# First feed-forward stage as a skewed pipeline of eight tile pairs, with more of its work on ScalarE

## The edit

The 16 tiles are taken as eight pairs, two neighbouring tiles of one sequence. Twelve steps are written out, without a loop; in step s pair s enters, and pairs s-1 to s-4 are at later points of the work. Buffers exist twice, for even and odd pairs. The weights of the up, query and gate products stay as they were, but a matmul of the up or query product covers both tiles. The gate of the output is multiplied into copies of the down and expert weights on GpSimd, once for each sequence, and GpSimd also clears the value tile. Normalizing and modulating are done by ScalarE, with a scale and a bias per partition, and so are two of the casts of the split; the third part is written by a subtraction. The keys of the second tile of a pair go to partitions 64 to 127, so that queries and keys of a pair make 640 columns. The removed lines are those of the function above; cut here are allocations, semaphores and some guards of buffers.

```diff
 NG = 8
 HD = 8
 PARTS = 3
...
+PAIRS = NT // 2
+PER_B = PAIRS // B
+ROW = 5 * P
 def ffn0_phase(nc, A, sh, sem):
...
+        down_b = [sb(f"f0_down_b{b}", [P, KT, DIM]) for b in range(B)]
+        exp_b = [sb(f"f0_exp_b{b}", [P, KT, DIM]) for b in range(B)]
...
+        parts = sb("qk_parts", [P, PAIRS, PARTS, ROW], BF16)
...
+        turned = {k: ctx.enter_context(nc.psum_tensor(f"f0_t{k}", [P, 512], F32)) for k in "ab"}
+        up_ps = ctx.enter_context(nc.psum_tensor("f0_u", [P, 512], F32))
+        de_ps = [ctx.enter_context(nc.psum_tensor(f"f0_de{t}", [P, 512], F32)) for t in range(2)]
+        q_ps = ctx.enter_context(nc.psum_tensor("f0_q", [P, 512], F32))
+        k_ps = ctx.enter_context(nc.psum_tensor("f0_k", [P, 512], F32))
+        lv_ps = ctx.enter_context(nc.psum_tensor("f0_lv", [P, 512], F32))
...
+        ident = sh.masks[:, 0:P]
+        def batch(p):
+            return p // PER_B
+        def chunk(p, t):
+            return 2 * (p % PER_B) + t
+        def rows(p, t):
+            return sh.x[:, chunk(p, t), batch(p), :]
...
         @block.sync
...
                 sp.dma_start(dst, src).then_inc(loaded, 16)
...
+            for p in range(PAIRS):
+                b, at = batch(p), batch(p) * T + chunk(p, 0) * P
+                sp.wait_ge(first_sb, p + 1)
+                sp.wait_ge(mid_sb, p + 1)
+                sp.wait_ge(last_sb, p + 1)
+                for ct in range(2):
+                    sp.dma_start(sh.scratch[:, ct * P:(ct + 1) * P, at:at + 2 * P].rearrange("i p t -> p i t"),
+                                 parts[:, p, :, ct * 2 * P:(ct + 1) * 2 * P]).then_inc(stored, 16)
+                for t in range(2):
+                    sp.dma_start(sh.scratch[:, 2 * P:2 * P + 64, at + t * P:at + (t + 1) * P].rearrange("i p t -> p i t"),
+                                 parts[64 * t:64 * (t + 1), p, :, 4 * P:5 * P]).then_inc(stored, 16)
+            sp.wait_ge(stored, 16 * 4 * PAIRS)
         @block.vector
         def _(dve):
...
+            def statistics(k, p, done, n):
+                q = p % 2
+                for t in range(2):
+                    dve.wait_ge(done, n + t + 1)
+                    if p >= 2:
...
+                    dve.bn_stats(stats[k][q][t][:], rows(p, t)).then_inc(st[k], 1)
+                for t in range(2):
+                    wait_apart(dve, sh, st[k], 2 * p + t + 1)
+                    if p >= 2:
...
+                    dve.bn_aggr(mean_var[k][q][:, t, :], stats[k][q][t][:]).then_inc(mv[k], 1)
+            def residual(p):
+                q = p % 2
+                for t in range(2):
+                    dve.tensor_tensor(yg[q][t][:], sh.y[:, chunk(p, t), batch(p), :], sh.gate[:, 0, 0, batch(p), :], ALU.mult).then_inc(gated, 1)
+                for t in range(2):
+                    dve.wait_ge(gated, 2 * p + t + 1)
+                    dve.tensor_tensor(rows(p, t), rows(p, t), yg[q][t][:], ALU.add).then_inc(x1, 1)
+                statistics("a", p, x1, 2 * p)
+            def choose(p):
+                q = p % 2
+                wait_apart(dve, sh, lg, p + 1)
+                for t in range(2):
+                    dve.max(top[q][:, t, :], logits[q][:, t, :]).then_inc(tops, 1)
+                dve.wait_ge(tops, 2 * p + 2)
+                if p >= 2:
+                    dve.wait_ge(ex, p - 1)
+                dve.tensor_tensor(gap[q][:], top[q][:, :, 1:2], top[q][:, :, 0:1], ALU.subtract).then_inc(gaps, 1)
+            def weigh(p):
+                q = p % 2
+                dve.wait_ge(ex, p + 1)
+                dve.tensor_scalar(r1[q][:], gap_e[q][:], 1.0, None, ALU.add).then_inc(rt, 1)
+                wait_apart(dve, sh, rt, 4 * p + 1)
+                dve.reciprocal(r1[q][:], r1[q][:]).then_inc(rt, 1)
+                dve.wait_ge(rt, 4 * p + 2)
+                dve.tensor_tensor(route[q][:], gap_e[q][:], r1[q][:], ALU.mult).then_inc(rt, 1)
+                dve.wait_ge(rt, 4 * p + 3)
+                dve.tensor_tensor(route[q][:], route[q][:], r1[q][:], ALU.add).then_inc(rt, 1)
+            def mixture(p):
+                q = p % 2
+                dve.wait_ge(rt, 4 * p + 4)
+                for t in range(2):
+                    dve.wait_ge(mm_de, 2 * p + t + 1)
+                    dve.scalar_tensor_tensor(tmp[q][t][:], de_ps[t][:, 256:512], route[q][:, t:t + 1], rows(p, t),
                                              ALU.mult, ALU.add).then_inc(moe, 1)
...
+                    dve.wait_ge(moe, 2 * p + t + 1)
+                    dve.tensor_tensor(rows(p, t), tmp[q][t][:], de_ps[t][:, 0:256], ALU.add).then_inc(x2, 1)
+                statistics("b", p, x2, 2 * p)
+            def values(p):
+                dve.wait_ge(mm_v, p + 1)
+                if p == 0:
+                    dve.wait_ge(v_one, 1)
+                at = batch(p) * CH + chunk(p, 0)
+                dve.tensor_tensor(sh.v_aug[:, at:at + 2, :, 0:HD], lv_ps[:, 256:384].rearrange("p (a g d) -> p a g d", a=2, g=NG),
+                                  b_v[:].rearrange("p (g d) -> p g d", g=NG).unsqueeze(1).to_broadcast([P, 2, NG, HD]), ALU.add).then_inc(v_sb, 1)
+            def remainder(p):
+                dve.wait_ge(first_sb, p + 1)
+                dve.tensor_tensor(qk[p % 2][:], qk[p % 2][:], parts[:, p, 0, :], ALU.subtract).then_inc(rest, 1)
+            def last_part(p):
+                dve.wait_ge(mid_sb, p + 1)
+                dve.tensor_tensor(parts[:, p, 2, :], qk[p % 2][:], parts[:, p, 1, :], ALU.subtract).then_inc(last_sb, 1)
+            dve.wait_ge(loaded, 176)
+            for s in range(PAIRS + 4):
+                if tail(s, 0):
+                    residual(s)
+                if tail(s, 4):
+                    remainder(s - 4)
+                if tail(s, 2):
+                    mixture(s - 2)
+                if tail(s, 4):
+                    last_part(s - 4)
+                if tail(s, 1):
+                    choose(s - 1)
+                    weigh(s - 1)
+                if tail(s, 3):
+                    values(s - 3)
...
         @block.gpsimd
...
+            def spread(k, p):
+                q = p % 2
+                pool.wait_ge(mv[k], 2 * p + 2)
...
+                pool.tensor_tensor(rstd[k][q][:], mean_var[k][q][:, :, 1], sh.pw[:, 1:2].to_broadcast([P, 2]), ALU.add).then_inc(var[k], 1)
+                pool.tensor_tensor(shift[k][q][:], mean_var[k][q][:, :, 0], minus[:], ALU.mult).then_inc(neg[k], 1)
+                pool.wait_ge(var[k], p + 1)
+                pool.tensor_tensor(rstd[k][q][:], rstd[k][q][:], sh.pw[:, 0:1].to_broadcast([P, 2]), ALU.pow).then_inc(pw[k], 1)
+                pool.wait_ge(pw[k], p + 1)
+                pool.wait_ge(neg[k], p + 1)
+                pool.tensor_tensor(shift[k][q][:], shift[k][q][:], rstd[k][q][:], ALU.mult).then_inc(sft[k], 1)
+            def scale(b):
+                for dst, src in ((down_b[b], w_down), (exp_b[b], w_exp)):
+                    pool.tensor_tensor(dst[:], src[:], sh.gate[:, 0, 1, b, :].unsqueeze(1).to_broadcast([P, KT, DIM]), ALU.mult).then_inc(fold, 1)
...
+            for s in range(PAIRS + 2):
+                if tail(s, 0):
+                    spread("a", s)
+                if s == 0:
+                    pool.wait_ge(loaded, 176)
+                    scale(0)
+                    pool.memset(sh.v_aug[:], 0.0).then_inc(vinit, 1)
+                    pool.wait_ge(vinit, 2)
+                    pool.memset(sh.v_aug[:, :, :, HD:HD + 1], 1.0).then_inc(v_one, 1)
+                if s == 1:
+                    for b in range(1, B):
+                        scale(b)
+                if tail(s, 2):
+                    spread("b", s - 2)
         @block.scalar
         def _(act):
...
+            def norm(k, p):
+                q = p % 2
+                act.wait_ge(sft[k], p + 1)
+                if p >= 2:
+                    act.wait_ge(trn[k], p - 1)
+                for t in range(2):
+                    ins = act.activation(normed[k][q][:, t, :], rows(p, t), ACT.Identity, scale=rstd[k][q][:, t:t + 1],
+                                         bias=shift[k][q][:, t:t + 1])
+                ins.then_inc(nrm[k], 1)
+            def modulate(k, p, layer, half_of_layer, reader):
+                q, b = p % 2, batch(p)
+                act.wait_ge(trn[k], p + 1)
+                if p >= 2:
+                    for s, v in reader:
+                        act.wait_ge(s, v)
+                for c in range(KT):
+                    ins = act.activation(h[k][q][:, c, :], turned[k][:, c * 256:(c + 1) * 256], ACT.Identity,
+                                         scale=sh.mod[:, layer, 3 * half_of_layer + 1, c, b:b + 1],
+                                         bias=sh.mod[:, layer, 3 * half_of_layer, c, b:b + 1])
+                ins.then_inc(hid[k], 1)
+            def logits_out(p):
+                q = p % 2
+                act.wait_ge(lg_ps, p + 1)
+                if p >= 2:
+                    act.wait_ge(tops, 2 * (p - 1))
```

(256 more changed lines are left out.)

4 lines of the change are left out of this document (removed).

## The computation

```python
x = x + ga * attention_0                       # first layer
h = layernorm(x) * (1 + cb) + sb
logits = h @ W_gate.T                          # 8 experts
rw = softmax(top_k(logits, 2))
shared_out = relu(h @ W_up.T) @ W_down.T
expert_out = h @ W_expert
x = x + gb * (shared_out + sum(rw) * expert_out)
h = layernorm(x) * (1 + ca1) + sa1             # second layer
q = h @ Wq + bq                                # 256 columns
k = h @ Wk + bk                                # 64 columns
v = h @ Wv + bv                                # 64 columns
```

## Where the time went without the edit

| | before |
|---|---|
| time, median of 3 | 4306.17 us |
| lowest, highest | 4306.15, 4310.77 us |
| the profiled execution's own time | 4314.4 us |
| its span | 4312.6 us |
| TensorE matmul busy | 3955.9 us (92%) |
| VectorE busy | 3379.6 us (78%) |
| ScalarE busy | 3000.0 us (70%) |
| GpSimd busy | 998.7 us (23%) |
| mean granted TensorE clock | 0.953 |

### Profiler output for the unedited kernel

One profiled execution on the slowest core, in us unless ns is written; L12 is line 12 of the kernel. 1 busy time (PEld: TensorE's weight loads), 2 busy tenths in 40 slices (PEclk: granted clock), 3 DMA queues, 4 the chain that ended last, 5 costly groups with the idle time before them and its releaser, 6 DMA issues. The chain is left out here.

```text
span 4312.6 us, 97405 instructions
## 1 busy us (share of the span) xinstructions
PE 3955.9 (92%) x29300; PEld 2214.5 (51%) x29300; DVE 3379.6 (78%) x7312; ACT 3000.0 (70%) x9812; POOL 998.7 (23%) x1600
## 2 busy tenths in 40 slices
PE   5699999999999999999999999965599999996999
PEld 4366666666666666666666666654223223232455
DVE  4788888888888888888888888845688778782333
ACT  0588888888888888888888888831077667674211
POOL 1133333333333333333333333311000000000211
PEclk7899999999999999999999999976699999998999
DMA  2110111110110101101111111000110000001000
GB/s 77 38 36 25 35 30 30 35 34 30 35 30 30 35 25 39 35 25 35 30 30 37 33 30 35 25 12 19 32 15 16 17 17 21 16 8 45 5 5 10
DMA packets 146521, 120.11 MB, mean 28 GB/s; under 512 B 55873, under 2 KB 122945, under 8 KB 146002
## 3 DMA queue, kind: packets, MB, share of 16 engines
q1 hardware_dynamic: 146386, 118.45, 9.6%
HBM read 74.45 MB, written 6.29 MB: 19 GB/s over the span
## 5 line engine op out<-in xcount | busy, mean ns | idle before, releaser
L1783 ACT ACTIVATE probs<-s_ps 128x512 f32<-128x512 f32 x1024 | 556.6, 598 | 288.1 <-PE s_ps L1717 281.9
L1855 DVE TENSOR_REDUCE row_max<-m_ps 128x1 f32<-128x1024 f32 x512 | 607.6, 1216 | 112.0 <-PE m_ps L1706 112.0
L1002 DVE SCALAR_TENSOR_TENSOR conv<-raw,taps,conv 128x512 f32<-128x512 f32 x768 | 550.3, 745 | 0.0
L1239 POOL TENSOR_TENSOR gated<-o,z_silu 128x512 f32<-128x512 f32 x128 | 162.3, 1268 | 1604.0 <-DVE o L1109 1591.2
L540 PE MATMUL bank<-h_res,w_qkv 128*128 (+1 forms) x1024 | 510.5, 622 | 11.7 <-DMA w_qkv<-in_L_attn_W_qkvz 8.8
L1058 DVE COPY_PREDICATED z_neg<-block_masks_sb,bank 128x512 f32<-128x512 int32 x512 | 374.5, 732 | 145.2 <-PE bank L618 135.3
L879 ACT ACTIVATE r_blk<-bank 32x128 f32<-32x128 f32 x1536 | 405.4, 264 | 13.4
L1717 PE MATMUL s_ps<-q_rows,k_rows 99*128 99x512 bf16 x1024 | 317.5, 387 | 34.8 <-issue 20.9
L1706 PE MATMUL m_ps<-k_rows,q_rows 96*128 96x512 bf16 x1024 | 286.6, 396 | 42.0 <-DMA k_rows<-ones_row 30.1
L1717 PEld LDWEIGHTS s_ps<-q_rows,k_rows 99*128 99x128 bf16 x1024 | 98.8, 97 | 359.2 <-ACT probs L1783 224.1
L715 PE MATMUL bank<-w_out,o_t 128*128 (+1 forms) x1024 | 277.8, 394 | 0.8 <-ACT o_t L928 0.8
(11 more groups left out here) (263 smaller groups left out, 8646.6 us busy)
## 6 DMA issues: line engine op xcount, KB each, us to landing
h_in<-h_res SPq DMA_DIRECT2D x128, 256.0 KB, 2.6
decay<-gate_sums SPq DMA_DIRECT2D x128, 256.0 KB, 3.4
q_rows<-qk_rows SPq DMA_DIRECT2D x288, 32.0 KB
w_qkv<-in_L_attn_W_qkvz SPq DMA_DIRECT2D x16, 512.0 KB, 3.7
w_z<-in_L_attn_W_qkvz SPq DMA_DIRECT2D x16, 256.0 KB, 2.8
w_out<-in_L_attn_W_out SPq DMA_DIRECT2D x16, 256.0 KB, 3.3
wmod<-in_L_wmod SPq DMA_DIRECT2D x2, 1536.0 KB, 8.1
qk_rows<-qk_parts SPq DMA_DIRECT2D x16, 192.0 KB, 2.2
```

What stands on the lines that cost most here:

```text
L1002: dve.scalar_tensor_tensor(conv[j][:, a], src, w, conv[j][:, a], ALU.mult, ALU.add).then_inc(dve_conv, 1)
L1783: act.activation(probs[slot % 2][:, h, :], ring(u, p, ("s", slot, h))[:], ACT.Exp, scale=float(HD) ** -0.5).then_inc(exp, 1)
L1855: dve.tensor_reduce(row_max[hq][:, t % 16:t % 16 + 1], m_ps[t % 2][:], AX.X, ALU.max).then_inc(red, 1)
```

## On the chip

The edit saved 2.5% of the run time.

| | before | after |
|---|---|---|
| time, median | 4306.31 us | 4198.31 us |
| lowest, highest | 4306.15, 4310.77 us | 4194.71, 4202.13 us |
| span of the profiled execution | 4312.6 us | 4200.3 us |
| stage: last result of the first attention to first load of the second | 225.5 us | 121.7 us |

The change made the program faster by 108.0 us: ratio 0.9747, 95% interval 0.973 to 0.9764. 103.8 us of the 112.3 us between the two profiled spans lie in the stage.

The account below looks back on a forecast made before the run. The order of work, not an engine, limited the stage; TensorE would become the limit. Steps of 98 us, fill 27 and drain 23 make 148 against 213, removing about 64 us: 4242 us, between 4222 and 4266.

Parts of the forecast that it names:

- the limit moves to TensorE, and its clock rises: In the stage's skewed steps: TensorE becomes the limit at 12.0 us per pair, and being busier is granted a higher clock.
- the time of a step, 14 us: One skewed step of the stage, semaphore gaps included, takes 14 us instead of 27 per pair.
- 12.0 us of TensorE work: TensorE per pair: 16 matmuls of 256 columns at 394 ns and 20 narrower ones or transposes at up to 285 ns.
- instead of 98: Seven steps between the first and last contraction of the stage take 98 us.
- the fill, 27 us: Start of the stage's pipeline: about 27 us, GpSimd's weight scaling and clearing of the value tile among it.
- The drain, 23 us: End of the stage's pipeline, closing with evict, split and store: about 23 us.
- The sum: Whole stage: steps, fill and drain take 148 us against 213 for four rounds, removing about 64 us.
- The way to end slower: Stage: in-order queues lock steps, TensorE stays at half clock, twelve steps take 228 us, giving about 4321 us; slower 0.03.
- VectorE was booked too high: Work per pair in the stage: VectorE about 9.2 us, ScalarE about 7.5 us.

## Review

### Why the gain was larger than predicted

**The main cause** is the skewed order. In the kernel before, each round of four tiles did every operation for all its tiles before the next one, so TensorE waited twice in each round for tiles to be normalized, 88.7 us in all with the 16.6 us at the start of the stage, and the mean granted clock was 0.69. With eight pairs in five skewed positions it always has work of another pair: the stage fell from 225.5 to 121.7 us. With the old order put back and everything else of the change kept, the program took 4273.6 us instead of 4198.3, and the stage 193.6 us: 71.9 of the 103.8 us go with the order, about 12 of them (an estimate, not run) because the pairs of a round then share PSUM banks. The remaining 31.9 us come from the rest of the change, which was not taken apart within the old order: work on ScalarE, 64 records per pair instead of 80, the gate folded into weights, no loop. The skew over the operations of the kernel before was not run either, so the two shares hold in this order of putting them back.

**Right: the limit moves to TensorE, and its clock rises.** In the steady part TensorE is busy for 60.00 of 60 us at a granted clock of 1.00. Adding four matmuls per pair made a full step 1.73 us longer; adding 1.77 us of VectorE work per pair left it at 10.31 us.

**Wrong: the time of a step, 14 us.** It was summed from 12.0 us of TensorE work and 2 us for semaphore gaps. A full step took 10.31 us, and TensorE had no gaps in it: the larger half of the error is the allowance for gaps, on an engine that had become the limit.

The 12.0 us had two errors that partly cancelled, so that the sum was nearer than its working. It counted 36 matmuls and transposes per pair, where a float32 matmul leaves two records and a pair has 64; and it took for each the mean duration of one record (394 and 285 ns). Records overlap, and the mean says how long one is under way, not how far apart they start. The 16 wide matmuls were booked at 6.3 us and take 7.08 of the 10.31 us from start to start; the 20 narrow ones and transposes were booked at 5.7 us and take 3.23, the eight key records among them 0.60. The distance stood in the trace of the kernel before, where groups of four records of 256 columns start 0.86 us apart, 216 ns per record, as they do now:

```profile
2888.09 1.03 PE L1526 MATMUL f_a<-f_exp,f_ha 128*128 128x256 f32 x4
2888.95 1.03 PE L1524 MATMUL f_a<-f_down,f_relu 128*128 128x256 f32 x4
```

Busy time over count, in the two rows that gave 394 and 285 ns, is closer too: 278.1 us over 1,024 records and 218.3 us over 4,096 are 272 and 53 ns, and 32 records at each make 10.4 us, though the single values are off (the measured means are 221 and 101 ns). From the first contraction (the expert and down products) to the last, 72.6 us passed instead of 98: 25.4 us of the error.

**Wrong: the fill, 27 us.** It took 13.9 us, from the first residual product at 2866.6 to the first contraction at 2880.5 us. The work on GpSimd that was counted into it was hidden: the clearing of the value tile (3.51 us) and the scaling of the second sequence's weights (1.27 us each) ran while TensorE worked on the first pair; ScalarE waited 4.0 us for GpSimd, once. That is 13.1 us of the error. The drain, 23 us, took 24.7.

**The sum.** 13.9 + 72.6 + 24.7 = 111.2 us instead of 148, against 214.9 us before instead of 213: 103.7 us rather than 65. The medians lie 108.0 us apart. The two profiled executions lie 112.3 us apart, and most of what the stage leaves of that, 7.6 us, is a shorter second attention (last section), which the forecast did not have.

**The way to end slower did not occur.** It had the in-order queues lock the steps to each other and TensorE stay at half clock. The granted clock was 0.50 until 2880 us, then 0.99 and 0.83, and 1.00 from 2900 us on.

**VectorE was booked too high**, without effect on the sum. In the four full steps from 2901.99 to 2943.23 us it is busy for 30.05 us and ScalarE for 29.33, so 7.5 and 7.3 us per step, where 9.2 and 7.5 were booked. The move to ScalarE is worth 21.8 us: with normalizing, modulating and two casts back on VectorE, the skewed kernel took 4220.1 us, at 13.80 us per full step. Of the two halves of the change's name, the pipeline is thus the larger.

### What to carry to other kernels

When no engine of a stage is near its limit, look at what the busiest one waits for: an order that finishes each operation for a whole batch puts the latency of the chain into every round, and a skew over the same operations can hide it without making any operation cheaper. To predict the step that results, count the records that the trace shows and take the distance from one start to the next, not the mean duration of a record; on the engine that becomes the limit, an allowance for gaps needs a reason of its own (here there were none). Read the step that came out where every position is filled: a mean over all steps (9.86 us here) hides that a full one takes 10.31. Then test the limit from both sides: work added there must show, work added elsewhere must not.

### What the runs showed of the hardware that was not expected

**A cast of more columns took less time on VectorE.** With the casts on VectorE in the skewed kernel, 640 contiguous columns took 0.48 us (groups of VectorE, 2900 to 2960 us):

```profile
L1475 DVE TENSOR_TENSOR qk<-qk,qk_parts 128x640 f32<-128x640 f32 x4 | 3.2, 792 | 0.0
...
L1505 DVE CAST qk_parts<-qk 128x640 bf16<-128x640 f32 x4 | 1.9, 482 | 0.0
```

In the kernel before, 384 columns written as three separate strips took 0.54 us (groups of VectorE, 2926 to 3088 us):

```profile
L1459 DVE CAST qk_parts<-qk 128x384 f32 x24 | 11.6, 544 | 0.0
```

The Trainium skill, "VectorE: DVE Perf Modes", section "What auto-detection actually checks", says that an operation with a single source takes a mode that uses both ports, if source and destination lie in SBUF and their outermost dimensions (of more than one element) are both even or equal. The one run of 640 agrees, at 0.75 ns per column with all fixed cost in it. The three strips, at 1.42, leave a question: the kernel names three strips of 128 on both sides, and three and three are equal. They would fail the condition if the source's strips, which touch, count as one run of 384; no run here shows whether they do, and the two kernels differ in more than the layout, so that the layout is the cause is not shown. On ScalarE the same cast of 640 columns took 0.74 us; the move of the casts was not cheaper, it only went to an engine with room.

**Scale and bias from a column cost ScalarE time.** Modulating 256 columns, both operands read per partition, took 553 ns, normalizing 592 ns; a plain Relu of 256 columns took 378 ns before. The Trainium skill, "ScalarE: Activation LUTs", section "What ACT_TABLE_LOAD costs", gives each such operand about 93 ns. The trace agrees: the queries, 256 columns with a bias alone, took 468 ns, so one operand costs 90 ns and two cost 175, all three read from PSUM. Normalizing reads from SBUF.

**Outside the stage, the second attention was shorter**, 841.4 instead of 849.0 us, though its code is the same. Three waits of TensorE that the profile gives to nothing else took 20.9 us before (TensorE's waits, 3080 to 3930 us):

```profile
PE s_ps L1717 <- issue: 20.9, 3, 7.2
```

and 11.0 us after (2977 to 3820 us):

```profile
PE s_ps L1867 <- issue: 11.0, 3, 4.0
```

In the four experiments they took 10.3 to 11.6 us, and the attention 837.8 to 840.4. They move with the new stage as a whole, in either order; what makes them shorter was not tried and stays open.
